# GpSimd's splits of contexts, values and weights placed one per pair of key tiles, each behind a subtraction on VectorE

## The chip, the cores and the metric

One Trainium2 chip, all 8 of its cores. Each core runs the same program on its own 4 of the 32 batch elements, and no core talks to another. The metric is the device time in microseconds of the slowest core.

## The reference, cut to what matters

One decoder layer with the norm behind each part, on `x` of 32 x 56 x 128 and a context of 32 x 1500 x 96:

```python
x = _layernorm(x + _L0_attn_ref(x, Wq, Wk, Wv, Wp, bp))          # causal, 16 heads of 8, 4 groups
x = _layernorm(x + _L0_xattn_ref(x, ctx_768, Wq, Wk, Wv, Wo, bo)) # 8 heads of 64 over 1500 keys
x = _layernorm(x + _L0_ffn_ref(x, gate_w, w_gate, ...))           # 8 experts, top 2, and a shared one
```

The change lies in the cross attention. For each batch element it is `softmax(q k^T / 8) v` over 1500 keys, with q 448 rows (8 heads x 56) and a context of 96 columns. The feed-forward part computes every expert for every row and weighs it by a gate: softmax of 8 logits, the top two of them, divided by their sum.

## The kernel before, in words

Each of the five engines runs one program of its own; semaphores order them. One function, `schedule()`, writes a single list of work items, `SCHEDULE`, and every engine walks that list and does its own part of each item in that order. So the place of an item in the list sets its place in the queue of every engine that takes part in it. An engine never overtakes: an instruction that waits holds up all that stands behind it.

**High and low parts.** TensorE reads fp32r. To keep fp32 accuracy each operand is split: ScalarE copies the raw value to a rounded high part, and another engine subtracts, `lo = raw - hi`. For three kinds of data the subtraction is GpSimd's: `split_ct` (L1061) for a chunk of the transposed context, 96x500, three chunks per batch element; `split_v` (L1067) for the values, 125x384, three parts per batch element; `split_w` (L1073) for a piece of the feed-forward weights, 128x768, nine pieces in all. For the softmax's numerators it is VectorE's: `probs_lo` (L909, the instruction is L912), 125x896, one for each pair of key tiles.

**The main loop** runs over n = 0..3 (batch element) and t = 0..11 (key tile of 125 keys); below, (n, t) is a step. A pair of tiles u = t // 2 is handled like this: `scores` on TensorE (L625 to L627) for both tiles, then at the odd t `exp(n, u)` on ScalarE, twice over the same scores, once into `p_hi` (L796) and once into `p_whole` (L798); two steps later `lo(n, u)` on VectorE makes `p_lo`; then `sums` on TensorE (L640 to L642) multiplies `p_hi` and `p_lo` into the values. `sums(n, t)` waits for `plo_set` at each even t (L634). Meanwhile the row maxima of the next batch element run: `max` (L598 on TensorE, L901 on VectorE) through two banks `ps_a`, so the matmul of one maximum waits until VectorE has reduced the one two before it (L603).

**The end of the loop**, n = 3, also carries the output of the first pair of batch elements and its gate. `logits` gives VectorE two small instructions at (3, 7), then GpSimd raises e to the logits (`logits`, L1081, the instruction is L1084), then VectorE's `gate` runs in three parts: part 0 at (3, 9) waits for that power (`gate_exp`, L964), part 1 stands at (3, 10), and `lo(3, 4)` stands behind both at (3, 11). After the loop come the last sums, and among them `gu` 0 and 1, the first matmuls of the feed-forward part, which wait until all nine weight pieces are split (L653).

**Loads.** SyncE issues the loads in the order of the list. The load of the next context chunk, of the next values or of a later weight piece waits for the split that frees its raw buffer (`load_ct`, `load_v`, `load_w`, L390 to L407).

**Where the splits stand before**: `ct` items at the ends of steps 0, 2, 6 and 8, `v` items at the ends of steps 11, 1 and 5, and `w` items 4 to 8 at (0, 3), (0, 9), (1, 3), (1, 8) and (2, 7), ahead of the `lo` of their step.

Of the kernel before, what the change touches and what calls it, by code (L numbers as in the profile page):

```python
# [17 lines left out]
B = B_ALL // CORES  # L18
# [42 lines left out]
def schedule():  # L61

    plan = []

    def add(*items):
        plan.extend(items)

    def groups(name, p, *gs):
        add(*((name, p, g) for g in gs))

    add(("fill", 11, 0), ("S0k", 0), ("S0q", 0), ("fill", 5, 0), ("prod_qk", 0))
    groups("S1", 0, 0, 1, 2, 3)  # L80
    add(("fill", 3, 0), ("ct", 0, 0), ("S2", 0), ("S0k", 1), ("S3", 0, 0), ("S3", 0, 1), ("S0q", 1), ("S3", 0, 2),
        ("S3", 0, 3))
    groups("S1", 1, 0, 1)
    groups("S4", 0, 0, 1, 2, 3)
    add(("S1", 1, 2), ("fill", 2, 0), ("O", 0), ("S1", 1, 3), ("S5", 0), ("S6", 0), ("stats1", 0), ("S2", 1),
        ("prod_qk", 1), ("x1", 0), ("fill", 3, 0), ("S7", 0), ("S8", 0, 0), ("xq_lo", 0, 0), ("S8", 0, 1),
        ("xq_lo", 0, 1), ("w", 0), ("ct", 0, 1))

    between = {0: [("S3", 1, 0), ("ct", 0, 2)], 1: [("S3", 1, 1)], 2: [("prod_vo", 0)], 3: [("S3", 1, 2), ("v", 0, 0)],
               4: [("w", 1), ("S3", 1, 3)], 5: [("prod_vo", 1)], 6: [("S4", 1, 0), ("S4", 1, 1), ("S4", 1, 2), ("S4", 1, 3)],  # L90
               7: [("v", 0, 1)], 8: [("O", 1), ("w", 2)], 9: [("ct", 1, 0)], 10: [("w", 3)], 11: [("v", 0, 2), ("fill", 2, 2)]}
    for k in range(MAXES):
        add(("max", 0, k), *between.get(k, ()))
    add(("mrow", 0), ("fill", 3, 2))

    paces = {0: (0, 1, 1, 1, 1, 2, 2, 2, 2), 1: (0, 1, 2, 1, 2, 1, 2, 1, 2), 2: (1, 1, 2, 1, 2, 1, 2, 1, 1)}
    lane = {(n, 10): [("mrow", n + 1)] for n in range(B - 1)}  # L100
    lane |= {(0, 0): [("S5", 1)], (0, 2): [("S6", 1), ("stats1", 1)], (0, 4): [("x1", 1)], (0, 5): [("S7", 1)],
             (0, 7): [("S8", 1, 0)], (0, 9): [("xq_lo", 1, 0)],
             (1, 0): [("S8", 1, 1)], (1, 3): [("xq_lo", 1, 1)]}

    after = {(3, 0): [("Y", 0, 0)], (3, 1): [("Y", 0, 1)], (3, 2): [("Y", 0, 2), ("stats2", 0)], (3, 4): [("x2", 0)],
             (3, 5): [("X2T", 0)], (3, 7): [("logits", 0)], (3, 9): [("gate", 0, 0)], (3, 10): [("gate", 0, 1)],
             (3, 11): [("gate", 0, 2)]}
    weights = {(0, 3): 4, (0, 9): 5, (1, 3): 6, (1, 8): 7, (2, 7): 8}
    for n in range(B):
        for t in range(STEPS):  # L110
            add(("scores", n, t))
            if t == 4 and n:
                add(("save", n - 1))
            if t % 2:
                add(("exp", n, t // 2))
            add(*lane.get((n, t), ()))
            if (n, t) in weights:
                add(("w", weights[n, t]))
            if t % 2 and t >= 3:
                add(("lo", n, t // 2 - 1))  # L120
            elif n and t == 1:
                add(("lo", n - 1, USES - 1))
            add(*after.get((n, t), ()))
            if n + 1 < B:
                first, count = sum(paces[n][:t]), sum(paces[n][t:t + 1])
                add(*(("max", n + 1, k) for k in range(first, first + count)))

            if t == 5:
                add(("sums", n, 0))
            if t >= 5 or t < 4 and n:  # L130
                add(("sums", n, t - 4) if t >= 5 else ("sums", n - 1, NT - 4 + t))
            if t == 0 and n < B - 1:
                add(("ct", n + 1, 2 if n else 1))
            if (n, t) == (0, 2):
                add(("ct", 1, 2))
            if t in (6, 8) and n + 2 < B:
                add(("ct", n + 2, (6, 8).index(t)))
            if t == 11 and n + 1 < B:
                add(("v", n + 1, 0))
            if t in (1, 5) and n:  # L140
                add(("v", n, 1 + t // 5))


    def unit(m):
        for name, j in (("gu", m), ("hid", m), ("turn", m - 1), ("split", m - 1), ("down", m - 2)):
            if 0 <= j < PAIRS * UNITS:
                add((name, j))

    add(("lo", B - 1, USES - 1), ("sums", B - 1, 8), ("sums", B - 1, 9), ("gu", 0), ("gu", 1), ("sums", B - 1, 10),
        ("sums", B - 1, 11), ("hid", 0), ("hid", 1), ("save", B - 1), ("turn", 0), ("split", 0), ("gu", 2), ("hid", 2),  # L150
        ("Y", 1, 0), ("turn", 1), ("split", 1), ("Y", 1, 1), ("down", 0), ("Y", 1, 2), ("stats2", 1))
    between = {3: [("x2", 1)], 4: [("X2T", 1)], 5: [("logits", 1)], 7: [("gate", 1, 0)], 8: [("gate", 1, 1)],
               9: [("gate", 1, 2)], 11: [("out", 0)], 12: [("put", 0)]}
    for m in range(3, PAIRS * UNITS + 2):
        unit(m)
        add(*between.get(m, ()))
    add(("out", 1), ("put", 1))
    return plan


SCHEDULE = schedule()
PROLOGUE = SCHEDULE.index(("scores", 0, 0))

# [18 lines left out]
def bass_decoder_layer(nc, x_t, x_n, ctx_n, ctx_t, s_w, s_wp_t, s_bias, x_wqk, x_wvo, gate_w, w_all, consts, out):  # L182
    with ExitStack() as ctx:
# [3 lines left out]
        def bits(ap):  # L187
            return ap.bitcast(F32)
# [10 lines left out]
        def sems(names):  # L199
            return [sem(name) for name in names.split()]  # L200
# [105 lines left out]
        a_full, a_max, b_full, exp_raw, plo_set, pv_done = sems(  # L306
            "a_full a_max b_full exp_raw plo_set pv_done")
# [67 lines left out]
        def w_parts(i):  # L375

            if i < GU_PIECES:
                return [part[:, i * W_PIECE:(i + 1) * W_PIECE] for part in gu_hl]
            first = (i - GU_PIECES) * DOWN_BLOCKS
            return [wd_hl[:, first:first + DOWN_BLOCKS, k, :] for k in range(2)]  # L380

        def w_source(i):
            raw = w_raw[:, i % 2, :]
            return raw if i < GU_PIECES else raw.rearrange("p (b c) -> p b c", c=C)
# [646 lines left out]
        def _(pool):  # L1031
# [22 lines left out]
            def norm_of(item, p):  # L1054
                inverse(norm(item), p)
# [109 lines left out]
```

## Time and profile before

| | us |
|---|---|
| median of 3 runs | 163.85 (163.25 to 164.33) |
| the profiled execution, its own time | 162.68 |
| its span (slowest core, core 3) | 160.9 |
| spans of the 8 cores | 158.5 to 160.9 |
| TensorE busy | 141.2 (88%) |
| VectorE busy | 111.9 (70%) |
| ScalarE busy | 89.3 (56%) |
| GpSimd busy | 61.6 (38%) |
| mean granted TensorE clock of the cores | 0.967 to 0.996 |

The span is counted from the first to the last instruction of one core; the profiled execution's time is 1.78 us longer than the slowest span. Between about 44 and 125 us the main loop runs. Times in the rows below are from the start of a core's own span.

### The profile page before, as it was taken

What the parts mean: (1) busy time and instruction counts of PE and PEld (TensorE: products, weight loads), DVE (VectorE), ACT (ScalarE), POOL (GpSimd) and SP (SyncE); (2) the same over time, 40 slices, a digit from 0 to 9 for tenths busy, and PEclk for the clock granted to TensorE, in tenths of its full rate; (3) what the DMA queues carried; (4) which work ended last, traced back from release to release, by engine and by line L of the source; (5) the groups of instructions that cost most, each with busy time, mean ns of one, the idle gap of its engine ahead of it and who ended that gap; (6) DMA issues with size and microseconds to landing.
All of it is one profiled execution on the core that took longest, in us unless ns stands there. A gap on an engine that the chain in (4) does not pass through costs nothing.

```text
span 160.9 us, 2253 instructions; the slowest of 8 cores (158.5 to 160.9 us)
## 1 busy us (share of the span) xinstructions
PE 141.2 (88%) x759; PEld 105.3 (65%) x759; DVE 111.9 (70%) x231; ACT 89.3 (56%) x157; POOL 61.6 (38%) x68
## 2 busy tenths in 40 slices
PE   6698888897897799998899999999799997999960
PEld 2174636663564587886678878798587775867840
DVE  6457564768189948389997898749747597788552
ACT  3031521885597067879587776676758723444420
POOL 7014003499989421754573802623460001401001
PEclk9999999999999789999999999999999999999998
DMA  6899620055565601310430001300000000000000
GB/s 117 187 222 231 162 78 0 0 144 145 147 112 182 194 5 48 94 52 4 110 128 2 0 0 17 130 0 0 0 4 0 0 0 2 0 2 4 14 0 14
DMA packets 4819, 10.26 MB, mean 64 GB/s; under 512 B 676, under 2 KB 2900, under 8 KB 4808
## 3 DMA queue, kind: packets, MB, share of 16 engines
q1 hardware_dynamic: 4520, 9.68, 23.0%
q10 hardware_dynamic: 288, 0.45, 1.5%
q8 instruction: 6, 0.10, 0.3%
q14 instruction: 5, 0.04, 0.1%
HBM read 10.01 MB, written 0.11 MB: 63 GB/s over the span
## 4 chain that ended last, share of the span: by engine, by line
PE 59%; DVE 26%; DMA 4%; issue 4%; POOL 3%; ACT 2%; POOLq 0%; SPq 0%; DVEq 0%
DVE mx L904 6%; DVE p_lo L912 6%; PE ps_a L604 6%; PE ps_u L640 5%; PE ps_u L642 4%; PE ps_u L641 4%; PE ps_b L625 4%; PE ps_b L626 4%; PE ps_b L627 4%; DMA sw<-in_s_w 4%; DVE r_ln L927 3%; PE ps_b L683 2%; PE ps_a L658 2%; PE ps_a L660 2%; PE ps_a L659 2%
## 5 line engine op out<-in xcount | busy, mean ns | idle before, releaser
L904 DVE TENSOR_REDUCE mx<-ps_a 112x1 f32<-112x500 f32 x48 | 31.1, 672 | 12.9 <-PE ps_a L604 12.7
L912 DVE TENSOR_TENSOR p_lo<-p_whole,p_hi 125x896 fp32r<-125x896 f32 x24 | 32.2, 1346 | 5.5 <-ACT p_whole L798 5.5
L796 ACT ACTIVATE p_hi<-ps_b 125x896 fp32r<-125x896 f32 x24 | 22.1, 920 | 23.3 <-PE ps_b L627 23.1
L604 PE MATMUL ps_a<-ct_hi,xq_hi 96*112 96x500 f32 x48 | 18.7, 416 | 4.1 <-DVE mx L904 3.2
L798 ACT ACTIVATE p_whole<-ps_b 125x896 f32<-125x896 f32 x24 | 21.9, 913 | 0.0
L1070 POOL TENSOR_TENSOR v_lo<-v_raw,v_hi 125x384 fp32r<-125x384 f32 x12 | 13.2, 1100 | 18.3 <-ACT v_hi L708 18.2
L1044 POOL TENSOR_TENSOR rstd<-mv,eps 112x1 f32<-112x1 f32 x6 | 3.2, 538 | 43.7 <-DVE mv L882 43.7
L640 PE MATMUL ps_u<-p_hi,v_hi 125*97 125x448 f32 x48 | 18.4, 383 | 0.2 <-DVE p_lo L912 0.2
L1064 POOL TENSOR_TENSOR ct_lo<-ct_raw,ct_hi 96x500 fp32r<-96x500 f32 x12 | 15.9, 1326 | 6.0 <-ACT ct_hi L708 6.0
L625 PE MATMUL ps_b<-xq_hi,ct_hi 97*125 97x448 f32 x48 | 18.1, 377 | 0.0
L626 PE MATMUL ps_b<-xq_lo,ct_hi 96*125 96x448 f32 x48 | 17.9, 372 | 0.0
L642 PE MATMUL ps_u<-p_hi,v_lo 125*96 125x448 f32 x48 | 17.8, 370 | 0.0
L627 PE MATMUL ps_b<-xq_hi,ct_lo 96*125 96x448 f32 x48 | 17.7, 370 | 0.0
L641 PE MATMUL ps_u<-p_lo,v_hi 125*97 125x448 f32 x48 | 17.7, 370 | 0.0
L604 PEld LDWEIGHTS ps_a<-ct_hi,xq_hi 96*112 96x112 f32 x48 | 8.2, 175 | 9.5 <-issue 7.4
L811 ACT ACTIVATE p_s<-ps_a 112x256 f32<-112x256 f32 x18 | 6.9, 385 | 12.9 <-PE ps_a L660 12.8
L1076 POOL TENSOR_TENSOR gu_lo<-w_raw,gu_hi 128x768 fp32r<-128x768 f32 x6 | 11.2, 1862 | 7.0 <-ACT gu_hi L708 7.0
L683 PE MATMUL ps_b<-wd_hl,v_hi 128*112 128x256 f32 x36 | 10.4, 341 | 0.4 <-DVE v_lo L998 0.4
L625 PEld LDWEIGHTS ps_b<-xq_hi,ct_hi 97*125 97x125 f32 x48 | 9.0, 188 | 2.5 <-ACT xq_hi L708 0.5
L993 DVE SCALAR_TENSOR_TENSOR ct_raw<-ps_a,wt,p_s 112x256 f32<-112x256 f32 x16 | 7.7, 482 | 4.2 <-ACT p_s L811 3.9
L626 PEld LDWEIGHTS ps_b<-xq_lo,ct_hi 96*125 96x125 f32 x48 | 9.2, 191 | 1.0
L627 PEld LDWEIGHTS ps_b<-xq_hi,ct_lo 96*125 96x125 f32 x48 | 9.1, 191 | 0.9
(215 smaller groups left out, 284.5 us busy)
## 6 DMA issues: line engine op xcount, KB each, us to landing
w_raw<-in_w_all SPq DMA_DIRECT2D x9, 384.0 KB, 3.9
ct_raw<-in_ctx_t SPq DMA_DIRECT2D x12, 187.5 KB, 4.6
v_raw<-in_ctx_n SPq DMA_DIRECT2D x4, 562.5 KB
p_whole<-in_x_wqk SPq DMA_DIRECT2D x1, 448.0 KB, 7.7
p_whole<-in_x_wvo SPq DMA_DIRECT2D x1, 448.0 KB, 8.3
sw<-in_s_w ACTq DMA_DIRECT2D x1, 256.0 KB, 6.1
cst<-in_consts ACTq DMA_DIRECT2D x1, 181.5 KB, 3.5
xt<-in_x_t SPq DMA_DIRECT2D x1, 112.0 KB, 3.7
```

The source lines that it names most:

```text
L604: mm(ps_a[k % 2][0:PT, 0:CHUNK], xq_hi[0:CX, n, r * PT:(r + 1) * PT], ct_hi[0:CX, s, chunk * CHUNK:(chunk + 1) * CHUNK], start=True, stop= ...
L625: mm(dst, ct_hi[:, s, keys], xq_hi[:, n, :], start=True, stop=False)
L626: mm(dst, ct_hi[0:CX, s, keys], xq_lo[:, n, :], start=False, stop=False)
L627: ins = mm(dst, ct_lo[:, s, keys], xq_hi[0:CX, n, :], start=False, stop=True)
L640: mm(ps_u[0:CX + 1, 0:XR], v_hi[0:KT, s, t, :], hi, start=(t == 0), stop=False, skip_group_check=True)
L641: mm(ps_u[0:CX + 1, 0:XR], v_hi[0:KT, s, t, :], lo, start=False, stop=False, skip_group_check=True)
L642: ins = mm(ps_u[0:CX, 0:XR], v_lo[0:KT, s, t, :], hi, start=False, stop=(t == NT - 1), skip_group_check=True)
L796: act_f(p_hi[use % 3][0:KT, :, :], src, ACT.Exp, scale=X_SCALE)
L798: act_f(p_raw[use % 2][0:KT, :, :], src, ACT.Exp, scale=X_SCALE).then_inc(exp_raw, 1)
L904: reduce(mx[:, r, chunk:chunk + 1], ps_a[k % 2][0:PT, 0:CHUNK], AX.X, ALU.max).then_inc(a_max, 1)
L912: tt(p_lo[use % 3][0:KT, :, :], p_raw[use % 2][0:KT, :, :], bits(p_hi[use % 3][0:KT, :, :]), ALU.subtract).then_inc(plo_set, 1)
L1064: ptt(ct_lo[:, s, cols], ct_raw[0:CX, c, :], bits(ct_hi[0:CX, s, cols]), ALU.subtract)\
```

## The change

A table `splits` names, for 21 odd steps (n, t), one split each; (0, 0) keeps `ct(1, 1)`. Each split now stands behind the `lo` of its step in the list. A new function, `behind_lo`, makes GpSimd wait until `plo_set` has counted every `lo` that stands ahead of the split in the list. The amount of work is the same; weight pieces 5 to 8 move from n = 0, 1, 2 to n = 2 and 3.

```diff
-    weights = {(0, 3): 4, (0, 9): 5, (1, 3): 6, (1, 8): 7, (2, 7): 8}
+    splits = {(0, 3): ("ct", 1, 2), (0, 5): ("w", 4), (0, 7): ("ct", 2, 0), (0, 9): ("ct", 2, 1), (0, 11): ("v", 1, 0),
+              (1, 1): ("v", 1, 1), (1, 3): ("ct", 2, 2), (1, 5): ("v", 1, 2), (1, 7): ("ct", 3, 0), (1, 9): ("ct", 3, 1),
+              (1, 11): ("v", 2, 0), (2, 1): ("v", 2, 1), (2, 3): ("ct", 3, 2), (2, 5): ("v", 2, 2), (2, 7): ("w", 5),
+              (2, 9): ("w", 6), (2, 11): ("v", 3, 0), (3, 1): ("v", 3, 1), (3, 3): ("w", 7), (3, 5): ("v", 3, 2),
+              (3, 7): ("w", 8)}
...
-            if (n, t) in weights:
-                add(("w", weights[n, t]))
             if t % 2 and t >= 3:
                 add(("lo", n, t // 2 - 1))
             elif n and t == 1:
                 add(("lo", n - 1, USES - 1))
+            if (n, t) in splits:
+                add(splits[n, t])
             add(*after.get((n, t), ()))
...
+            def behind_lo(item):
+
+                place = SCHEDULE.index(item)
+                if place > PROLOGUE:
+                    wait(pool, plo_set, sum(s[0] == "lo" for s in SCHEDULE[:place]))
...
             def split_ct(item, n, c):
                 s, cols = n % 2, slice(c * CHUNK, (c + 1) * CHUNK)
+                behind_lo(item)
                 pool.wait_ge(cthi_set, CHUNKS * n + c + 1)
```

`split_v` and `split_w` get the same line. The rows at the ends of the steps that placed `ct` and `v` items before are gone.

TensorE and VectorE keep their order. GpSimd's queue at the start of the main loop, before (`rstd1` is the norm of the second pair, `x_rows1` a residual for a later part, `gu_lo` a weight piece):

```order
L1044 TENSOR_TENSOR rstd1<-mv1,eps 112x1
L1046 TENSOR_TENSOR rstd1<-rstd1,nhalf 112x1
L1064 TENSOR_TENSOR ct_lo<-ct_raw,ct_hi 96x500
L1076 TENSOR_TENSOR gu_lo<-w_raw,gu_hi 128x768
L1059 TENSOR_TENSOR x_rows1<-x_ln1,bias2 112x128
```

And the same place in the changed kernel:

```order
L1046 TENSOR_TENSOR rstd1<-mv1,eps 112x1
L1048 TENSOR_TENSOR rstd1<-rstd1,nhalf 112x1
L1067 TENSOR_TENSOR ct_lo<-ct_raw,ct_hi 96x500
L1061 TENSOR_TENSOR x_rows1<-x_ln1,bias2 112x128
L1081 TENSOR_TENSOR gu_lo<-w_raw,gu_hi 128x768
```

The weight piece and the residual have changed places.

GpSimd's queue at the end of the main loop, before (`wd_hl` is a weight piece, `rstd0` the norm of the first pair ahead of the feed-forward part, `g8<-euler,g8` the power for the gate):

```order
L1070 TENSOR_TENSOR v_lo<-v_raw,v_hi 125x384 x2
L1076 TENSOR_TENSOR wd_hl<-w_raw,wd_hl 128x6x128
L1070 TENSOR_TENSOR v_lo<-v_raw,v_hi 125x384 x2
L1044 TENSOR_TENSOR rstd0<-mv0,eps 112x1
L1046 TENSOR_TENSOR rstd0<-rstd0,nhalf 112x1
L1070 TENSOR_TENSOR v_lo<-v_raw,v_hi 125x384
L1084 TENSOR_TENSOR g8<-euler,g8 112x8
```

And the same place in the changed kernel:

```order
L1081 TENSOR_TENSOR wd_hl<-w_raw,wd_hl 128x6x128
L1074 TENSOR_TENSOR v_lo<-v_raw,v_hi 125x384 x2
L1046 TENSOR_TENSOR rstd0<-mv0,eps 112x1
L1048 TENSOR_TENSOR rstd0<-rstd0,nhalf 112x1
L1081 TENSOR_TENSOR wd_hl<-w_raw,wd_hl 128x6x128
L1074 TENSOR_TENSOR v_lo<-v_raw,v_hi 125x384
L1081 TENSOR_TENSOR wd_hl<-w_raw,wd_hl 128x6x128
L1089 TENSOR_TENSOR g8<-euler,g8 112x8
```

Two weight pieces, 7 and 8, now stand behind the norm, and piece 8 stands directly ahead of the power.

ScalarE's queue there, before (`u_s` saves the sums of n = 2, `x2t_hi` is the transposed input of the feed-forward part; two `p_` rows are one `exp`, the first shown is `exp(3, 1)`):

```order
L796 ACTIVATE p_hi1<-ps_b1 125x896
L798 ACTIVATE p_whole<-ps_b1 125x896
L708 ACTIVATE u_s<-ps_u 97x8x56
L796 ACTIVATE p_hi2<-ps_b0 125x896
L798 ACTIVATE p_whole<-ps_b0 125x896
L708 ACTIVATE x2t_hi<-side 128x112
L708 ACTIVATE v_hi<-v_raw 125x4x96
L796 ACTIVATE p_hi0<-ps_b1 125x896
L798 ACTIVATE p_whole<-ps_b1 125x896
L796 ACTIVATE p_hi1<-ps_b0 125x896
L798 ACTIVATE p_whole<-ps_b0 125x896
```

And the same place in the changed kernel:

```order
L792 ACTIVATE p_hi1<-ps_b1 125x896
L794 ACTIVATE p_whole<-ps_b1 125x896
L704 ACTIVATE wd_hl<-w_raw 128x6x128
L704 ACTIVATE u_s<-ps_u 97x8x56
L792 ACTIVATE p_hi2<-ps_b0 125x896
L794 ACTIVATE p_whole<-ps_b0 125x896
L704 ACTIVATE v_hi<-v_raw 125x4x96
L704 ACTIVATE x2t_hi<-side 128x112
L792 ACTIVATE p_hi0<-ps_b1 125x896
L794 ACTIVATE p_whole<-ps_b1 125x896
L704 ACTIVATE wd_hl<-w_raw 128x6x128
L792 ACTIVATE p_hi1<-ps_b0 125x896
```

The copy of piece 7 has come ahead of `u_s` and `exp(3, 2)`, and the copy of piece 8 stands between `exp(3, 3)` and `exp(3, 4)`.

## Rows read from the trace of the kernel before

**Rows 1.** Page: busy times; the chain by engine; the group of L912; weight loads

```profile
PE 141.2 (88%) x759; PEld 105.3 (65%) x759; DVE 111.9 (70%) x231; ACT 89.3 (56%) x157; POOL 61.6 (38%) x68
...
PE 59%; DVE 26%; DMA 4%; issue 4%; POOL 3%; ACT 2%; POOLq 0%; SPq 0%; DVEq 0%
...
L912 DVE TENSOR_TENSOR p_lo<-p_whole,p_hi 125x896 fp32r<-125x896 f32 x24 | 32.2, 1346 | 5.5 <-ACT p_whole L798 5.5
...
w_raw<-in_w_all SPq DMA_DIRECT2D x9, 384.0 KB, 3.9
```

**Rows 2.** Waits, 45 to 130 us, core 3: us in total, times, longest

```profile
PE ps_a L604 <- DVE mx L904: 2.6, 4, 1.2
...
PE ps_u L640 <- DVE p_lo L912: 0.2, 1, 0.2
```

**Rows 3.** Timeline of VectorE, core 3: start, duration, what

```profile
49.50 3.01 DVE L912 TENSOR_TENSOR p_lo<-p_whole,p_hi 125x896 fp32r<-125x896 f32 x1
...
74.25 2.16 DVE L912 TENSOR_TENSOR p_lo<-p_whole,p_hi 125x896 fp32r<-125x896 f32 x1
```

**Rows 4.** Timeline of GpSimd, core 3

```profile
26.56 0.46 POOL L1059 TENSOR_TENSOR x_rows<-x_ln,bias 112x128 f32<-112x128 f32 x1 [0.52 <-DVE x_ln L886]
...
49.72 1.84 POOL L1076 TENSOR_TENSOR gu_lo<-w_raw,gu_hi 128x768 fp32r<-128x768 f32 x1
...
73.62 1.85 POOL L1076 TENSOR_TENSOR wd_hl<-w_raw,wd_hl 128x768 fp32r<-128x768 f32 x1 [2.51 <-ACT wd_hl L708]
...
77.37 1.25 POOL L1064 TENSOR_TENSOR ct_lo<-ct_raw,ct_hi 96x500 fp32r<-96x500 f32 x1
```

**Rows 5.** Timeline of TensorE, core 3; in brackets the idle time before

```profile
53.24 1.04 PE L604 MATMUL ps_a<-ct_hi,xq_hi 96*112 96x500 f32 x2 [1.22 <-DVE mx L904]
...
77.15 0.45 PE L604 MATMUL ps_a<-ct_hi,xq_hi 96*112 96x500 f32 x1 [0.64 <-DVE mx L904]
```

**Rows 6.** Windows, core 3: PE, PEld, DVE, ACT, POOL busy; granted clock; DMA

```profile
52.00:56.00 4.00, 2.64 (x9) 1.98 (x9) 3.94 (x6) 0.00 (x0) 2.02 (x2) 0.78 0.68 201
```

**Rows 7.** Windows, core 4, the same columns

```profile
48.00:52.00 4.00, 2.94 (x8) 2.14 (x9) 3.87 (x4) 3.17 (x6) 4.00 (x4) 0.69 0.57 184
```

**Rows 8.** Spans and mean granted clocks, cores 3, 4 and 7

```profile
core 3: 160.9 us, clock 0.987
core 4: 159.3 us, clock 0.977
...
core 7: 160.0 us, clock 0.985
```

**Rows 9.** Tile p_lo, cores 3, 4, 7: ns min/median/max, first and last start

```profile
L912 DVE TENSOR_TENSOR p_lo<-p_whole,p_hi x24: 1058/1090/3006, 46.8 to 124.5; 125x896 fp32r<-125x896 f32 x24
...
L912 DVE TENSOR_TENSOR p_lo<-p_whole,p_hi x24: 1058/1090/2999, 46.7 to 122.9; 125x896 fp32r<-125x896 f32 x24
...
L912 DVE TENSOR_TENSOR p_lo<-p_whole,p_hi x24: 1058/1089/3017, 47.5 to 123.7; 125x896 fp32r<-125x896 f32 x24
```

**Rows 10.** Timeline of ScalarE, core 3: a weight copy and the save of n = 2

```profile
99.92 0.84 ACT L708 ACTIVATE wd_hl<-w_raw 128x768 fp32r<-128x768 f32 x1
...
112.97 0.55 ACT L708 ACTIVATE u_s<-ps_u 97x448 f32<-97x448 f32 x1
```

**Rows 11.** Timeline of VectorE, core 3, end of the main loop

```profile
113.88 1.08 DVE L912 TENSOR_TENSOR p_lo<-p_whole,p_hi 125x896 fp32r<-125x896 f32 x1
...
119.31 1.09 DVE L912 TENSOR_TENSOR p_lo<-p_whole,p_hi 125x896 fp32r<-125x896 f32 x1 [1.12 <-ACT p_whole L798]
120.32 0.15 DVE L965 TENSOR_REDUCE g<-g 112x1 f32<-112x8 f32 x1
...
122.12 1.09 DVE L912 TENSOR_TENSOR p_lo<-p_whole,p_hi 125x896 fp32r<-125x896 f32 x1 [0.39 <-ACT p_whole L798]
```

**Rows 12.** Timeline of GpSimd, core 3: the power for the gate

```profile
118.26 1.65 POOL L1084 TENSOR_TENSOR g<-euler,g 112x8 f32<-112x8 f32 x1 [0.87 <-DVE g L959]
```

**Rows 13.** Timeline of TensorE's weight loads, core 3: the sums behind `lo(3, 4)`

```profile
123.27 0.16 PEld L640 LDWEIGHTS ps_u<-p_hi,v_hi 125*97 125x97 f32 x1 [0.35 <-DVE p_lo L912]
```

More of the change, by code:

```diff
@@ L131, in schedule @@
                 add(("sums", n, t - 4) if t >= 5 else ("sums", n - 1, NT - 4 + t))
[L132 to L141, printed above, removed]
+            if (n, t) == (0, 0):
+                add(("ct", 1, 1))
     def unit(m):
@@ L1068, in split_v @@
                 s, tiles = n % 2, slice(part * V_TILES, (part + 1) * V_TILES)
+                behind_lo(item)
                 pool.wait_ge(vhi_set, V_PARTS * n + part + 1)
@@ L1074, in split_w @@
                 hi, lo = w_parts(i)
+                behind_lo(item)
                 pool.wait_ge(w_hi_set, i + 1)
```

## The prediction

> **What bounds the kernel now.** I read the page first. TensorE is busy for 88% of the span and holds 59% of the chain that ended last; VectorE holds 26% of it, GpSimd 3%, ScalarE 2% [rows 1]. So time is won where TensorE stands still or where VectorE holds it up, and hardly by freeing GpSimd or ScalarE.
>
> The waits tell where TensorE stands still in the main loop: four times for a maximum on VectorE, 2.6 us together, and once for 0.2 us for the subtraction `p_lo`; no row has it waiting for ScalarE there [rows 2]. The timelines tell why. `p_lo` takes 1.09 us at the median and 1.346 in the mean, so 24 of them hold about 24 x 0.256 = 6.1 us of stretching [rows 1, 9]. The worst took 3.01 us at 49.50, while GpSimd began a weight split at 49.72 that ran 1.84 us; the next took 2.16 at 74.25, behind a weight split of 1.85 us begun at 73.62 [rows 3, 4]. A maximum stands behind each of them on VectorE, and a matmul of TensorE behind that: the waits of 1.22 us at 53.24 and 0.64 at 77.15 [rows 5]. So the two engines shut each other out, and 2.8 of the 6.1 us reach TensorE.
>
> Clocks matter too. Core 3 had a granted clock of 0.78 at 52 to 56 us, just behind that wait; core 4 had 0.69 at 48 to 52 [rows 6, 7]. From the first `p_lo` to the end core 3 took 160.9 - 46.8 = 114.1 us, core 4 112.6 and core 7 112.5 [rows 8, 9]. So the low clock of core 3 cost about 1.6 us, and that of core 4 nothing: it fell where TensorE would have waited for VectorE anyway.
>
> **The change, part by part.**
>
> *The first stall, at 49.50 us.* Behind `ct(1, 2)` GpSimd now has the small residual (0.46 us [rows 4]) and not the weight piece, which waits for `lo(0, 1)`. `p_lo` then loses 49.72 - 49.50 = 0.22 us to the split in hand and at most 0.46 to the residual, where it lost 3.01 - 1.09 = 1.92 [rows 3, 4, 9]. It ends 1.24 us earlier, as much as the whole wait of 1.22 us [rows 5]. Gain 1.2 us where the clock was full; on core 3 its 1.6 us of low clock as well, if that came from the wait; on core 4 something between 0 and 1.2, since a half-speed TensorE was there the later one: I take 0.3, near the lower end, as its low clock cost nothing.
>
> *The second, at 74.25.* The weight split there is replaced by a context split of 1.25 us [rows 4]. Its copy stands in the same place of ScalarE's queue, behind `exp(1, 1)`, and the new wait, for `lo(1, 0)`, is long over. So it meets the same `p_lo`: begun at 73.62 or a little sooner, it ends by 74.87 and holds `p_lo` up for 0 to 0.62 us, where 1.07 were lost. That is 0.45 to 1.07 us earlier, against a wait of 0.64 [rows 3, 5]. Gain 0.6.
>
> *The other waits.* The 0.2 us for `p_lo` goes [rows 2], since the two splits around it are now a pair of tiles apart. The two small waits left, 2.6 - 1.22 - 0.64 = 0.74 us together, are mostly of the order of maxima on VectorE, which stays. `ct(3, 2)` moves from (2, 0) to (2, 3) and its 1.25 us may meet `lo(2, 1)`, undisturbed now: -0.3 to +0.6 us, taken as 0.
>
> *Pieces 5 and 6* come at (2, 7) and (2, 9). The first stands where piece 8 stood; the second follows a subtraction, with nothing of TensorE's behind it. 0.
>
> *Piece 7 at (3, 3).* Its copy, 0.84 us, now comes ahead of `u_s` at 112.97 [rows 10], so `exp(3, 2)` and the first sums of n = 3 start later; TensorE waits for the second norm at that time, which hides it but for about 0.1. The split itself is ready at 112.97 + 0.84 + 0.1 = 113.9, and `lo(3, 1)` starts at 113.88 [rows 11]: a coin toss. 0 us if `lo` is first; if not, `lo` ends near 116.8 and its sums wait 0.6 us. I take 0.2, nearer the lower end because `lo` stands ready behind a short instruction. The Trainium skill (page "SBUF — State Buffer", section "Who interferes with whom") has a rule that speaks against this change: whichever of a VectorE instruction with two SBUF inputs and a GpSimd instruction that reads SBUF is issued first keeps the shared ports to its end. By that rule waiting for the last `lo` does not keep a split clear of the next one, and with the split first the term is 0.6 and the sum 0.4 higher. The stretched rows agree with the rule.
>
> *Piece 8 at (3, 7)* is the term that decides. GpSimd's queue now has it directly ahead of the power for the gate, and VectorE's `gate` parts 0 and 1 wait for that power with `lo(3, 4)` queued behind them. Now: the power runs from 118.26 for 1.65 us and is over before VectorE wants it at 120.32 [rows 11, 12]. After: piece 8's copy stands behind `exp(3, 3)`, which ended when `lo(3, 3)` was released, just before 119.31. So the copy ends near 119.2 + 0.84 = 120.0; `lo(3, 3)` holds GpSimd out until 119.31 + 1.09 = 120.4; the split (1.84) ends at 122.2; the power at 122.2 + 1.65 = 123.85. Gate parts 0 and 1 take 122.12 - 120.32 - 0.39 = 1.41 us, so `lo(3, 4)` starts at 125.25 where it started at 122.12, and ends at 126.35. The sums behind it were already waiting 0.35 us for it when they started at 123.27 [rows 10 to 13]. Loss 3.1 us; 2.8 if the split needn't wait for `lo(3, 3)`. TensorE has nothing else to do: `gu` stands behind those sums.
>
> *The clock behind that stall.* A wait of 1.22 us was followed by a low clock that cost 1.6 on one core and nothing on others. A stall of 3 us is longer than any in the loop now. 0 to 1.6 us; I take 1.0, above the middle for that reason.
>
> *Loads.* SyncE's loads keep their kinds and wait for the same splits; those of pieces 7 and 8 are now issued behind the splits of 5 and 6, the first of which follows the copy at 99.92 [rows 10] and the second a pair later, so near 103 and 107 (estimates). They land 3.9 us later [rows 1], some 6 and 8 us before their copies at 112.97 and 119.2. 0, with that cover. The waits for `plo_set` themselves: a split's copy on ScalarE comes behind the `exp` after the `lo` that it waits for, so the wait is mostly over when the copy is. 0 to TensorE.
>
> **The sum**, against the profiled execution (162.68 us: span 160.9 and 1.78 around it; the median of the runs shown, 163.85, is 1.17 above it):
> core 7: 160.0 - 1.2 - 0.6 - 0.2 + 0.2 + 3.1 + 1.0 = 162.3.
> core 4: 159.3 - 0.3 - 0.6 - 0.2 + 0.2 + 3.1 + 1.0 = 162.5.
> core 3: 161.6 if its low clock goes, 162.5 if it comes early as on core 4.
> The slowest core goes from 160.9 to 162.5, +1.6; by the profiled execution 164.3 us, at the runs' level 163.85 + 1.6 = 165.5 us. I predict 165.5.
>
> **The rivals.**
> 1. *Faster: VectorE sets the pace everywhere*, so that all 6.1 us of stretching come back: -6.1 + 3.1 + 1.0 = -2.0, 161.9 us. It decides if TensorE's waits for VectorE in the loop, now 2.8 us, really stand for more than 4.1. For it: VectorE is busy 3.94 of 4 us at 52 to 56 [rows 6]. Against it: most stretched subtractions have no wait of TensorE behind them [rows 2]. 0.08.
> 2. *The tail costs its 3.1 us and nothing follows*: no low clock, `lo(3, 1)` first. 160.0 - 2.0 + 3.1 = 161.1 on core 7, +0.2 to +1.1 on the slowest: about 164.5 us. For it: some cores kept a full clock behind the stall at 49 us. 0.27.
> 3. *The waits don't separate the engines*: the splits meet the next `lo` as before, `ct(3, 2)` and piece 7 collide at full price. Gains 0.6, losses 3.1 + 1.0 + 0.6 = 4.7, and with the clock's upper end up to 5.3: +4.1 to +4.7 on core 7, which is +3.2 to +3.8 on the slowest, near 167.4. For it: no new wait binds at 74.25. Against it: the pile-up of two at 49.50 does go. 0.13.
> 4. The forecast, 164.8 to 166.6 by the bounds of the clock and of core 4's gain: 0.52.
>
> **Numbers.** About 1% is what a measurement of this kernel can tell from no change, 1.64 us here: 162.2 and 165.5 are the borders. The forecast straddles the upper one (0.33 slower, 0.19 same), rival 2 lies within, with a little below (0.04), rival 3 above, rival 1 below with a little within (0.01). Together faster 0.11, same 0.43, slower 0.46. The range leaves out most of rival 1 and the upper end of rival 3: 163.4 to 167.6.
>
> **What would show it.** In the changed profile: the `p_lo` behind the first pair near 1.1 to 1.8 us, not 3.0, and the wait near 52 us gone; the longest `p_lo` below 2.2; their mean near 1.2 us; the power for the gate starting about 2 us after `lo(3, 3)` started, right behind a weight split; a wait of TensorE of about 3 us for `p_lo`, the longest of the loop, at the fifth pair of n = 3; and a granted clock below 1 in the window behind it. Wrong if the power still ends before VectorE's gate is due, if TensorE's wait there is under 1.5 us, or if VectorE's stalls in n = 1 and 2 shrink by more than TensorE's waits did.

## The result, and the profile after

The changed kernel takes 164.84 us (median of 20 runs, 163.5 to 166.88); the kernel before, in the same rounds, 163.55 us (161.93 to 164.81). The ratio is 1.0077, 95% interval 1.0045 to 1.011: slower by 0.8%, so within the 1% that was set as no change. Here and below a median counts every run, a ratio only those that did not fall into a slower state, and the profiles of e4 and e9 are of runs in that state. The profiled execution is a late one: 165.77 us, span 164.0, because on core 3 the first `p_lo` starts at 49.6 us where it started at 46.8 before [rows 9]. That start varies from core to core and from run to run, so the comparison below begins at the first `p_lo` of each core.

The page of the changed kernel: busy times, the chain by engine, the group of `p_lo`, weight loads.

```profile
PE 143.8 (88%) x759; PEld 106.5 (65%) x759; DVE 108.1 (66%) x231; ACT 89.4 (55%) x157; POOL 65.0 (40%) x68
...
PE 58%; DVE 16%; POOL 9%; DMA 6%; ACT 4%; issue 4%; POOLq 0%; SPq 0%; DVEq 0%
...
L908 DVE TENSOR_TENSOR p_lo<-p_whole,p_hi 125x896 fp32r<-125x896 f32 x24 | 28.3, 1178 | 4.7 <-ACT p_whole L794 4.6
...
w_raw<-in_w_all SPq DMA_DIRECT2D x9, 384.0 KB, 3.4
```

Beside [rows 1], `p_lo` fell from 32.2 to 28.3 us and its mean from 1346 to 1178 ns: the change does part the two engines. VectorE's share of the chain fell from 26% to 16% and GpSimd's rose from 3% to 9%. 3.9 us of stretching are gone, and yet the kernel is no faster. The waits of core 3, 45 to 133 us (engine, line and what it waited for: us in total, times, longest), say where they were given back.

```profile
PEld ps_u L636 <- DVE p_lo L908: 3.4, 1, 3.4
DVE g L961 <- POOL g L1089: 3.3, 1, 3.3
PE ps_u L636 <- DVE p_lo L908: 3.0, 1, 3.0
...
PE side L527 <- DVE x_ln L882: 1.1, 1, 1.1
...
PE ps_a L600 <- DVE mx L900: 0.5, 1, 0.5
```

TensorE's 2.6 us of waits for maxima [rows 2] have shrunk to one of 0.5; in their place stands one wait of 3.0 us for one `p_lo`, and right above it VectorE's wait of 3.3 us for GpSimd's `g`. The timelines of core 3 show that place. VectorE (start, duration, what, in brackets the idle time before):

```profile
52.29 1.36 DVE L908 TENSOR_TENSOR p_lo<-p_whole,p_hi 125x896 fp32r<-125x896 f32 x1
...
73.82 1.42 DVE L908 TENSOR_TENSOR p_lo<-p_whole,p_hi 125x896 fp32r<-125x896 f32 x1
...
112.20 1.08 DVE L908 TENSOR_TENSOR p_lo<-p_whole,p_hi 125x896 fp32r<-125x896 f32 x1
114.97 1.87 DVE L908 TENSOR_TENSOR p_lo<-p_whole,p_hi 125x896 fp32r<-125x896 f32 x1
117.79 1.09 DVE L908 TENSOR_TENSOR p_lo<-p_whole,p_hi 125x896 fp32r<-125x896 f32 x1 [0.61 <-ACT p_whole L794]
122.23 0.16 DVE L961 TENSOR_REDUCE g<-g 112x1 f32<-112x8 f32 x1 [3.34 <-POOL g L1089]
...
123.68 1.09 DVE L908 TENSOR_TENSOR p_lo<-p_whole,p_hi 125x896 fp32r<-125x896 f32 x1
```

GpSimd of the same core, end of the main loop:

```profile
112.28 2.71 POOL L1081 TENSOR_TENSOR wd_hl<-w_raw,wd_hl 128x768 fp32r<-128x768 f32 x1 [0.44 <-ACT wd_hl L704]
114.95 0.95 POOL L1074 TENSOR_TENSOR v_lo<-v_raw,v_hi 125x384 fp32r<-125x384 f32 x1
118.63 1.96 POOL L1081 TENSOR_TENSOR wd_hl<-w_raw,wd_hl 128x768 fp32r<-128x768 f32 x1 [2.73 <-ACT wd_hl L704]
120.55 1.65 POOL L1089 TENSOR_TENSOR g<-euler,g 112x8 f32<-112x8 f32 x1
```

And TensorE:

```profile
121.23 0.36 PE L637 MATMUL ps_u<-p_lo,v_hi 125*97 125x448 f32 x1
121.43 0.37 PE L638 MATMUL ps_u<-p_hi,v_lo 125*96 125x448 f32 x1
124.83 0.45 PE L636 MATMUL ps_u<-p_hi,v_hi 125*97 125x448 f32 x1 [3.03 <-DVE p_lo L908]
125.11 0.38 PE L637 MATMUL ps_u<-p_lo,v_hi 125*97 125x448 f32 x1
...
125.67 0.58 PE L636 MATMUL ps_u<-p_hi,v_hi 125*97 125x448 f32 x1
126.04 0.58 PE L637 MATMUL ps_u<-p_lo,v_hi 125*97 125x448 f32 x1
```

Read across the three: `lo(3, 3)` ends at 118.88; piece 8's split runs to 120.59; the power starts behind it, at 120.55, and ends at 122.20; VectorE's gate starts at 122.23; `lo(3, 4)`, queued behind the gate, at 123.68; the sums at 124.83. Before, the power had ended 0.4 us ahead of the gate's turn [rows 11, 12]. From 125.67 matmuls follow each other every 0.37 us where it was 0.20 ahead of the stall: the clock has fallen. Windows of core 3, columns as in [rows 6]:

```profile
120.00:124.00 4.00, 1.80 (x9) 1.21 (x7) 1.57 (x9) 3.25 (x4) 2.19 (x2) 1.00 0.00 0
124.00:128.00 4.00, 3.17 (x9) 2.46 (x10) 2.73 (x7) 0.25 (x1) 0.00 (x0) 0.67 0.00 0
```

Cores 6 and 7 had their low clock early and none behind the stall. Windows of core 6:

```profile
52.00:56.00 4.00, 4.00 (x14) 3.19 (x13) 2.15 (x4) 0.59 (x1) 2.55 (x2) 0.60 0.41 97
124.00:128.00 4.00, 2.99 (x14) 2.35 (x15) 3.30 (x8) 0.91 (x3) 0.00 (x0) 1.00 0.00 0
```

Cut at three starts of `p_lo`, each core's span falls into stretch A (first `p_lo` to `lo(3, 3)`), B (`lo(3, 3)` to `lo(3, 4)`) and C (from there to the end). In us, worked out from the timelines of VectorE and the spans:

| | A | B | C | sum |
|---|---|---|---|---|
| before, seven cores | 70.95 | 2.81 | 38.8 | 112.5 |
| before, core 3 (low clock at 52 to 56) | 72.52 | 2.81 | 38.8 | 114.1 |
| after, cores 0 to 5 (low clock behind the stall) | 68.2 | 5.90 | 40.35 | 114.45 |
| after, cores 6 and 7 (low clock at 52 to 56) | 69.6 | 5.89 | 38.8 | 114.35 |

So the loop gained 2.75 us, the tail lost 3.09, and the clock took 1.5 more: +1.9 on seven cores, but only +0.3 on core 3, which had already paid for a low clock before. A kernel's time is that of its slowest core, which may be why the medians stand only 1.29 us apart. This last step is argued from one profile of each kernel, and not shown.

### The profile page after: what moved, and what is told of

Same layout as the page of the kernel before. It is cut to its first block, busy times and chain, and to the rows that moved or that the text cites. A ratio compares the mean times of both kernels' runs of the same rounds, so it can differ in the third digit from the quotient of the medians.

```text
span 164.0 us, 2274 instructions; the slowest of 8 cores (159.9 to 164.0 us)
## 1 busy us (share of the span) xinstructions
PE 143.8 (88%) x759; PEld 106.5 (65%) x759; DVE 108.1 (66%) x231; ACT 89.4 (55%) x157; POOL 65.0 (40%) x68
## 4 chain that ended last, share of the span: by engine, by line
PE 58%; DVE 16%; POOL 9%; DMA 6%; ACT 4%; issue 4%; POOLq 0%; SPq 0%; DVEq 0%
PE ps_u L636 5%; PE ps_u L638 5%; PE ps_a L600 5%; PE ps_u L637 5%; PE ps_b L621 4%; PE ps_b L622 4%; PE ps_b L623 4%; DMA sw<-in_s_w 4%; DVE r_ln L923 3%; PE ps_a L654 2%; PE ps_b L679 2%; POOL gu_lo L1081 2%; DMA w_raw<-in_w_all 2%; PE ps_a L655 2%; PE ps_a L656 2%
## 5 line engine op out<-in xcount | busy, mean ns | idle before, releaser
L908 DVE TENSOR_TENSOR p_lo<-p_whole,p_hi 125x896 fp32r<-125x896 f32 x24 | 28.3, 1178 | 4.7 <-ACT p_whole L794 4.6
L1067 POOL TENSOR_TENSOR ct_lo<-ct_raw,ct_hi 96x500 fp32r<-96x500 f32 x12 | 17.1, 1429 | 16.6 <-ACT ct_hi L704 16.4
L1074 POOL TENSOR_TENSOR v_lo<-v_raw,v_hi 125x384 fp32r<-125x384 f32 x12 | 13.9, 1156 | 11.4 <-ACT v_hi L704 11.2
L807 ACT ACTIVATE p_s<-ps_a 112x256 f32<-112x256 f32 x18 | 6.9, 385 | 17.5 <-PE ps_a L656 17.4
L1081 POOL TENSOR_TENSOR gu_lo<-w_raw,gu_hi 128x768 fp32r<-128x768 f32 x6 | 11.8, 1960 | 7.0 <-ACT gu_hi L704 7.0
L636 PEld LDWEIGHTS ps_u<-p_hi,v_hi 125*97 125x97 f32 x48 | 7.9, 164 | 5.4 <-DVE p_lo L908 3.4
L688 PE MATMUL ps_a<-warm 128*128 128x512 bf16 x24 | 9.2, 536 | 1.3 <-POOL warm L1029 1.3
```

The costliest lines, as they stand in the source:

```text
L636: mm(ps_u[0:CX + 1, 0:XR], v_hi[0:KT, s, t, :], hi, start=(t == 0), stop=False, skip_group_check=True)
L908: tt(p_lo[use % 3][0:KT, :, :], p_raw[use % 2][0:KT, :, :], bits(p_hi[use % 3][0:KT, :, :]), ALU.subtract).then_inc(plo_set, 1)
```

## The experiments

The kernel before took 163.2 and 163.1 us in the two groups of runs. Stretches A, B and C are those above.

### e1_power_first: the power ahead of piece 8

In the changed kernel, at (3, 7) alone, the logits with their power come ahead of the split.

```diff
+            if (n, t) == (3, 7):
+                add(*after[n, t])
             if (n, t) in splits:
                 add(splits[n, t])
-            add(*after.get((n, t), ()))
+            if (n, t) != (3, 7):
+                add(*after.get((n, t), ()))
```

> The changed kernel with one swap: at step (3, 7) the gate's logits and their power come ahead of weight piece 8 in the list. Intervals of one core are counted as A, from the first p_lo to lo(3, 3); B, from lo(3, 3) to lo(3, 4); C, from lo(3, 4) to the end. Before the change, core 0: 71.0, 2.8 and 38.8 us; after it: 68.2, 5.9 and 40.4. Theory 1 (the gain lies in A and is whole; the loss is the power waiting behind piece 8, and the low clock behind that stall): A stays 68.2, B returns to 2.8, C to 38.8, so about 2.8 us less than before the change, ratio to before 0.983. Rival (VectorE's subtractions only get their stretching at another place: piece 8 now holds up lo(3, 4) or lo(3, 5) in full): B 4.6 or C 40, ratio 0.995 to 1.0.

Measured: 162.35 us (160.51 in the three of six runs that the ratio counts), ratio 0.988 (0.978 to 0.998). A 68.2, B 3.80, C 38.8, sum 110.8 on seven cores. Both losses hang on that one place in GpSimd's queue: 2.1 of the 3.1 us of B return, and with them all of C's 1.5. The 1.0 us missing in B was not expected. GpSimd, core 0:

```profile
113.82 1.65 POOL L1092 TENSOR_TENSOR g<-euler,g 112x8 f32<-112x8 f32 x1 [1.36 <-DVE g L958]
115.43 1.85 POOL L1084 TENSOR_TENSOR wd_hl<-w_raw,wd_hl 128x768 fp32r<-128x768 f32 x1
```

VectorE, core 0:

```profile
115.70 0.16 DVE L965 RECIPROCAL g<-g 112x1 f32<-112x1 f32 x1
115.89 1.42 DVE L966 TENSOR_SCALAR g<-g 112x8 f32<-112x8 f32 x1
117.35 0.17 DVE L969 MAX8 g<-g 112x8 f32<-112x8 f32 x1
```

The TENSOR_SCALAR on eight columns took 1.42 us and ended 0.03 after the split. In the changed kernel, where GpSimd is idle at that point, the same instruction took 0.23 (its row is in the last section). The split now hurts the gate directly, 1.2 us, instead of the power. The Trainium skill (page "SBUF — State Buffer", section "Who interferes with whom") says that `tensor_scalar` can, when its operands meet certain conditions, enter a mode in which VectorE takes the ports that it shares with GpSimd, and that whichever comes first then shuts the other out for its whole instruction. These rows agree.

### e2_no_waits: the new order without its waits

```diff
                 place = SCHEDULE.index(item)
-                if place > PROLOGUE:
+                if place < 0:
                     wait(pool, plo_set, sum(s[0] == "lo" for s in SCHEDULE[:place]))
```

> The changed kernel's order, without its new waits for plo_set. Theory 1 (the new order parts the splits from one another; the waits are over before the copies on ScalarE are, so they bind nowhere): as the changed kernel, ratio to before 1.005 to 1.011, A 68.2 us. Rival 2 (it is the waits that keep the splits clear of the subtractions): p_lo is stretched as before, mean 1.3 us or more, A 69.5 to 71 us, ratio 1.014 to 1.025.

Measured: 164.79 us, ratio 1.012 (1.004 to 1.019); A 68.15 on five cores, 69.6 on the three with an early low clock; B 5.90; C 40.3 to 41.5 on the five, 38.7 on the three. The tile `p_lo`, core 0 (ns least, median, most; first and last start):

```profile
L908 DVE TENSOR_TENSOR p_lo<-p_whole,p_hi x24: 1058/1085/1871, 48.3 to 124.5; 125x896 fp32r<-125x896 f32 x24
```

That is the changed kernel, down to the longest `p_lo`; the C of 41.4 and 41.5 on cores 1 and 4 is a longer low clock (last section). In the new order the added waits hold nothing back: all that the change does comes from where the splits stand.

### e3_waits_only: the waits in the old order

The kernel before with `behind_lo(item)` at the head of its three splits, its order kept.

```diff
             def split_w(item, i):
                 hi, lo = w_parts(i)
+                behind_lo(item)
                 pool.wait_ge(w_hi_set, i + 1)
```

> The kernel before with the new waits and its old order. Theory 1 (the order is what parts the splits): as before, A 71.0, B 2.8, C 38.8 us, p_lo 1.35 us in the mean. Rival 2 (the waits part them): p_lo 1.2 us in the mean, A 68 to 69.5.

Measured in a single run, so without an interval: 160.71 us; A 70.12 on six cores, 0.83 less than before (0.5 of it by `lo(1, 2)`), B 2.81, C 38.8. Where one split stood in time, the wait helps. GpSimd and VectorE, core 0, at the second stall:

```profile
72.34 3.36 POOL L1085 TENSOR_TENSOR wd_hl<-w_raw,wd_hl 128x768 fp32r<-128x768 f32 x1 [2.52 <-ACT wd_hl L708]
...
72.91 1.08 DVE L912 TENSOR_TENSOR p_lo<-p_whole,p_hi 125x896 fp32r<-125x896 f32 x1
```

Held behind `lo(1, 0)`, the split came too late to be first; it was the one stretched (3.36 us, 1.85 in [rows 4]) and `p_lo` took 1.08 where it took 2.16 [rows 3]. The first stall stayed as it was (`p_lo` 3.01 us again). I had expected no effect at all, so that was a miss: the waits are idle in the new order, not in every order.

### e4_piece8_late: one late piece in the old kernel

The kernel before, with piece 8 alone moved from (2, 7) to (3, 7).

```diff
-    weights = {(0, 3): 4, (0, 9): 5, (1, 3): 6, (1, 8): 7, (2, 7): 8}
+    weights = {(0, 3): 4, (0, 9): 5, (1, 3): 6, (1, 8): 7}
...
+            if (n, t) == (3, 7):
+                add(("w", 8))
             add(*after.get((n, t), ()))
```

> The kernel before with one move: weight piece 8 goes from (2, 7) to (3, 7), behind lo and ahead of the logits. Theory 1: B grows by 3.1 us and C by 1.5 (a low clock behind the stall), A stays 71.0 or falls by some tenths: ratio 1.025 to 1.030. Rival (the end of the loop has slack that takes part of it, and the changed kernel's loss came from pieces 5 to 7 too): ratio 1.00 to 1.012.

Measured: 168.49 to 172.26 us in four runs, of which one, 168.93, can be set against 163.2 before. That is a ratio of 1.035 with no interval, above the 1.025 to 1.030 expected, so the stretches are taken, from a run of 171.75 us: A 70.95 on five cores, B 5.90 on all eight, C 40.1 to 41.6. GpSimd and TensorE, core 0:

```profile
118.52 2.02 POOL L1078 TENSOR_TENSOR wd_hl<-w_raw,wd_hl 128x768 fp32r<-128x768 f32 x1 [2.69 <-ACT wd_hl L710]
120.50 1.64 POOL L1086 TENSOR_TENSOR g<-euler,g 112x8 f32<-112x8 f32 x1
...
124.78 0.51 PE L642 MATMUL ps_u<-p_hi,v_hi 125*97 125x448 f32 x1 [3.02 <-DVE p_lo L914]
```

The stall of 3.02 us and the loss of 3.09 in B come from this one move, with no other part of the change. Here three cores paid for a low clock twice (A 72.5 and C 40.3 to 41.6), which no core did in the profile of the changed kernel.

### e5_piece4_only: one early piece in the old kernel

The kernel before, with piece 4 alone moved from (0, 3) to (0, 5).

```diff
-    weights = {(0, 3): 4, (0, 9): 5, (1, 3): 6, (1, 8): 7, (2, 7): 8}
+    weights = {(0, 5): 4, (0, 9): 5, (1, 3): 6, (1, 8): 7, (2, 7): 8}
```

> The kernel before with one move: weight piece 4 goes from (0, 3) to (0, 5), so that the short residual and no weight piece stands behind ct(1, 2) on GpSimd. Theory 1 (the first stall goes by this alone): the second p_lo takes 1.4 us instead of 3.0, A falls by 1.45 us to 69.5 where the clock is full and stays 71.0 where it falls at the wait for the first pair's norm; B 2.8, C 38.8. As the slowest core is often one of the latter, the time is lower by 0 to 1.5 us, ratio 0.991 to 1.0. Rival (other moves of the change are needed for it, as GpSimd's queue is only late by another instruction): A 70.9 on all cores, ratio 1.0.

Measured: 161.63 us, ratio 0.990 (0.986 to 0.994). On four cores A 69.3, sum 110.9; on the four with a low clock at 48 to 56 us, A 70.7, sum 112.3. From the first `p_lo` to the third it takes 6.69 us at full clock, against 8.14 before, and 8.2 on the other four. So the first stall is worth 1.45 us by itself where the clock stays up, and there nothing where it falls. A as a whole gained 1.65, over half of what the change gains there.

### e6_filled_stall: the same stall with TensorE busy in it

In the changed kernel, 13 matmuls of 512 columns that compute nothing of use stand ahead of the sums that wait.

```diff
-    add(("lo", B - 1, USES - 1), ("sums", B - 1, 8), ("sums", B - 1, 9), ("gu", 0), ("gu", 1), ("sums", B - 1, 10),
+    add(("lo", B - 1, USES - 1), ("fill", 13, 0), ("sums", B - 1, 8), ("sums", B - 1, 9), ("gu", 0), ("gu", 1), ("sums", B - 1, 10),
```

> The changed kernel with 13 idle matmuls of 512 columns into an unused bank of TensorE ahead of the sums that wait for lo(3, 4), some 2.8 us of work in a stall of 3.0. Theory 1 (the 1.5 us in C are the low clock that follows the stall): the clock stays at 1.00 in the windows there, C falls from 40.4 to 38.9 us, B stays 5.9: 1.5 us less than the changed kernel, ratio to before 0.998 to 1.001. Rival (C is longer because the work behind the stall is bunched on VectorE and ScalarE, not for the clock): C stays 40.4, ratio 1.008.

Measured: 164.05 us, ratio 1.0076 (1.003 to 1.012). A 68.2 on five cores, B 5.9 and C 38.8 on all eight. Windows of core 0:

```profile
120.00:124.00 4.00, 3.83 (x18) 1.70 (x17) 2.35 (x10) 3.01 (x3) 1.40 (x1) 1.00 0.00 0
124.00:128.00 4.00, 3.96 (x19) 3.08 (x20) 2.85 (x8) 0.77 (x2) 0.00 (x0) 1.00 0.00 0
```

The stall is as long, the clock stays at 1.00, and C is back at 38.8: the 1.5 us in C were the clock's. But the time did not follow, and my ratio of 0.998 to 1.001 was a miss. Cores 1, 4 and 7 had their low clock early; core 1 in windows:

```profile
52.00:56.00 4.00, 4.00 (x15) 3.31 (x14) 2.23 (x4) 0.07 (x1) 2.04 (x2) 0.64 0.53 141
```

Those three take 114.3 us from the first `p_lo`, as in the changed kernel, and the others 112.9. As long as some cores pay early, sparing the rest the late payment leaves the slowest core where it is.

### e8_pieces_spread: no weight split in n = 3

In the changed kernel, pieces 7 and 8 go to (2, 7) and (2, 9), and 5 and 6 become second splits at (0, 11) and (1, 11).

```diff
-              (1, 11): ("v", 2, 0), (2, 1): ("v", 2, 1), (2, 3): ("ct", 3, 2), (2, 5): ("v", 2, 2), (2, 7): ("w", 5),
-              (2, 9): ("w", 6), (2, 11): ("v", 3, 0), (3, 1): ("v", 3, 1), (3, 3): ("w", 7), (3, 5): ("v", 3, 2),
-              (3, 7): ("w", 8)}
+              (1, 11): ("v", 2, 0), (2, 1): ("v", 2, 1), (2, 3): ("ct", 3, 2), (2, 5): ("v", 2, 2), (2, 7): ("w", 7),
+              (2, 9): ("w", 8), (2, 11): ("v", 3, 0), (3, 1): ("v", 3, 1), (3, 5): ("v", 3, 2)}
+    second = {(0, 11): ("w", 5), (1, 11): ("w", 6)}
...
+            if (n, t) in second:
+                add(second[n, t])
```

> The changed kernel with weight pieces 5 and 6 as a second split at (0, 11) and (1, 11), where VectorE has no maxima, and 7 and 8 at (2, 7) and (2, 9); no piece stands in n = 3. Theory 1: the whole gain without the loss: A 68.0 to 68.2, B 2.8, C 38.8, 109.8 us from the first p_lo on, ratio 0.975 to 0.988. Rival (two splits in one pair of tiles collide with lo(0, 5), lo(1, 0) or lo(1, 5) and the gain goes): A 69 to 71, ratio 0.99 to 1.0.

Measured: 160.51 us, ratio 0.984 (0.979 to 0.989). A 68.5, B 2.80, C 38.8, sum 110.1 on seven cores; core 2, with an early low clock, 111.5. The loop's gain stays but for 0.3, and the tail's loss is gone. By `lo(1, 0)` e8 is 0.48 us behind the changed kernel (core 0). `lo(0, 5)` and `lo(1, 0)` are not stretched there (1.09 and 1.07 us), so it is not the collision of the rival; piece 5's copy now stands ahead of the queries' on ScalarE, which was not tested by itself.

### e9_lo00_behind_norm: the first subtraction behind the norm

The kernel of e8, with `lo(0, 0)` moved to (0, 4), behind the first normalisation, for whose `rstd` GpSimd and then TensorE wait.

```diff
-            if t % 2 and t >= 3:
+            if (n, t) == (0, 4):
+                add(("lo", 0, 0))
+            if t % 2 and t >= 3 and (n, t) != (0, 3):
                 add(("lo", n, t // 2 - 1))
```

> As the kernel with the pieces spread, and lo(0, 0) stands at (0, 4) behind the norm x1 of the second pair on VectorE, where it stood at (0, 3) ahead of it. It tells what the low clock at 48 to 56 us comes from. Theory (lo(0, 0) shuts out the norm's short GpSimd instruction, 1.53 us instead of 0.19, TensorE waits 1.06 us for the norm, and on some cores the clock falls there): the wait goes, no core shows a low clock at 48 to 56, and all cores take the same time from then on; the slowest core gains 1.4 us or more over the kernel with the pieces spread, ratio 0.965 to 0.98. Rival (the low clock comes from elsewhere or the wait only moves to lo(0, 1)): some cores still show it, ratio as the kernel with the pieces spread.

Measured: 159.5 us, ratio 0.976 (0.970 to 0.982), the lowest here. The stretches are from a run of 163.44 us, whose core 2 began its first `p_lo` only at 52.5 us: A 67.5, B 2.80, C 38.8, sum 109.1 on all eight cores. A can't be set beside that of e8, since the first `p_lo` itself starts later: 1.56 us behind the norm's statistics, 0.66 in the other kernels. Counted from those statistics e8 takes 110.1 + 0.66 and e9 109.1 + 1.56 us, the same. GpSimd, core 1:

```profile
45.39 0.19 POOL L1050 TENSOR_TENSOR rstd<-mv,eps 112x1 f32<-112x1 f32 x1 [0.51 <-DVE mv L882]
```

And TensorE, core 1:

```profile
48.51 0.45 PE L604 MATMUL ps_a<-ct_hi,xq_hi 96*112 96x500 f32 x1 [0.87 <-DVE mx L904]
```

`rstd` takes 1.53 us in the changed kernel (at 49.18, core 3), where the first `p_lo` (49.57 to 50.65) shuts it out, and TensorE's wait of 1.06 us for `x_ln` follows. Here that wait is gone, and one of 0.87 for a maximum has come up: the time was moved, not won. What differs is the clock: at 48 to 56 us all eight cores have 1.00, and their sums lie within 0.13 us, while one core of e8 paid 1.4. One core in one profile is too few to show that the moved wait caused this. Whether e9 is the faster of the two is not settled, as their intervals overlap.

## Why the prediction was right or wrong

**The time.** 165.5 was predicted, 1.65 above the runs shown; 164.84 was measured, 1.29 above the runs beside it. It lies in the range, 0.66 us (0.4%) below the number. Of the three outcomes "same" came about, with 0.43, where "slower" had 0.46.

**Piece 8, the term that decides: as predicted.** The working has `lo(3, 4)` 125.25 - 119.31 = 5.94 us behind `lo(3, 3)`; it was 5.89, a loss of 3.09 for the 3.1 predicted. e4 makes it alone, e8 takes it away whole and e1 takes away 2.1 of it. One sign was written wrongly: the list of signs has the power "about 2 us" after `lo(3, 3)`, while the working gives 122.2 - 119.31 = 2.9; it was 120.55 - 117.79 = 2.76.

**Piece 7: the size met, the way to it not.** 0.2 was taken, 0.16 measured (`lo(3, 0)` to `lo(3, 3)`, 7.53 us before and 7.69 after). The toss went to `lo(3, 1)`, 1.08 us unhindered, but its split, held up to 2.71 us, pushed the next values' split onto `lo(3, 2)`, which took 1.87. Whether that made the 0.16, or the copy ahead of `exp(3, 2)`, stays open: in e8 `lo(3, 2)` still took 1.65, and yet the 0.16 was gone (7.51 on core 0).

**The waits: 0, right in the new order** (e2). e3's gain in the old order belongs to another kernel.

**The first stall, mis-sized.** 1.2 us, measured 1.45 at full clock (8.14 to 6.69 between the first and the third `p_lo`; e5 gives the same). For core 4's case 0.3 was taken; cores 6 and 7 show 0 (8.25). The second stall: 0.6, measured 0.51 (`lo(1, 1)` to `lo(1, 2)`, 3.98 and 3.47 on core 3).

**The other waits, the step that failed in the loop.** "The two small waits left ... are mostly of the order of maxima on VectorE, which stays", and only 0.2 was counted. The rest of the loop gained 0.97 us. Four rows of the kernel before, core 3, were passed over. VectorE, GpSimd (two), TensorE:

```profile
81.91 4.35 DVE L912 TENSOR_TENSOR p_lo<-p_whole,p_hi 125x896 fp32r<-125x896 f32 x2
...
81.39 1.84 POOL L1076 TENSOR_TENSOR wd_hl<-w_raw,wd_hl 128x768 fp32r<-128x768 f32 x1 [2.77 <-ACT wd_hl L708]
83.19 2.11 POOL L1064 TENSOR_TENSOR ct_lo<-ct_raw,ct_hi 96x500 fp32r<-96x500 f32 x1
...
93.47 0.45 PE L604 MATMUL ps_a<-ct_hi,xq_hi 96*112 96x500 f32 x1 [0.28 <-DVE mx L904]
```

The first row is two subtractions ("x2") with 2.2 us of stretching, more than the 1.9 of the worst single one: one beside piece 7's split, the other beside the context split queued directly behind it. The change takes piece 7 from that place and puts a pair of tiles between two splits. Looking for the longest single `p_lo` missed it. From (1, 2) on, n = 1 gained 0.5 us, and the wait at 93.47 went as well. About 0.6 us of the 2.93 gained in all stand in no wait of TensorE: the waits that went (1.22, 0.64, 0.18 and 0.28) sum to 2.32. The prediction had a sign for this: it would be wrong if VectorE's stalls in n = 1 and 2 shrank by more than TensorE's waits did. They did: the `p_lo` there took 17.4 us before and 14.2 after (core 3), 3.2 less, while 1.10 us of waits went (0.64, 0.18 and 0.28). That these `p_lo` made the rest of the gain is argued from the rows; no run moved piece 7 alone.

**The clock behind the stall: direction right, size 1.5 for 1.0** (C, e6).

**Core 4's sum, the step that failed between the cores.** "core 4: 159.3 - 0.3 - 0.6 - 0.2 + 0.2 + 3.1 + 1.0" adds a late low clock to a core that has an early one: +3.2. Cores 6 and 7, that case after, show no late one, and stand at +1.9. That is no rule, as in e4, with the first stall in place, core 0 had an early low clock (0.74 at 48 to 52 us) that cost nothing (A 70.98) and a late one that cost 1.5 (C 40.36). Nor did core 7's sum (+2.3) hold: -2.93 + 0.16 + 3.09 + 1.53 = +1.85 on core 0. The forecast came near the time in part by luck: the loop's gain was underestimated by 0.9 us and the clock's cost by 0.5, and the two errors have opposite signs.

**A row read too simply.** "The stretched rows agree with the rule", that whichever is issued first keeps the ports, holds for the row at 74.25. The one at 49.50 does not agree by its starts: `p_lo` stood ahead of the split at 49.72, which yet ran its 1.84 us unhindered [rows 3, 4]. The last section has two more of the kind.

**The rivals.** Rival 1 falls: 3.9 of the 6.1 us of stretching went, and 2.9 reached TensorE. Rival 2's time (164.5) is the nearest, but its mechanism fell on six cores of eight. Rival 3 falls with the `p_lo` at 52.29 (1.36 us) and 73.82 (1.42).

What stays open is which cores take the low clock early and which late; no run was made to tell.

## What to carry to other kernels

Where a long auxiliary instruction is moved in an in-order queue, look first for the short one that it now precedes and for who waits for that: here 1.96 us of splitting ahead of a power of 1.65 cost 3.1 us and a clock drop. Two engines that shut each other out are parted by where their work stands, and a wait only helps if it binds; measure the two apart. And judge a change by stretches of each core, since the slowest core's time mixes late starts and low clocks with it.

## What the runs showed that was not expected

**Tiny instructions are shut out too.** e1's TENSOR_SCALAR, 112x8, took 1.42 us beside a split; the same in the changed kernel, core 3:

```profile
122.62 0.23 DVE L963 TENSOR_SCALAR g<-g 112x8 f32<-112x8 f32 x1
```

The reductions and reciprocals on eight columns or one, beside the same split, kept their 0.16 us.

**A split can be shut out by a `p_lo` that has not started by the record.** GpSimd and VectorE, changed kernel, core 3:

```profile
49.18 1.53 POOL L1046 TENSOR_TENSOR rstd<-mv,eps 112x1 f32<-112x1 f32 x1 [0.51 <-DVE mv L878]
...
89.27 2.45 POOL L1074 TENSOR_TENSOR v_lo<-v_raw,v_hi 125x384 fp32r<-125x384 f32 x1 [1.04 <-ACT v_hi L704]
...
49.57 1.08 DVE L908 TENSOR_TENSOR p_lo<-p_whole,p_hi 125x896 fp32r<-125x896 f32 x1
...
88.66 1.26 DVE L900 TENSOR_REDUCE mx<-ps_a 112x1 f32<-112x500 f32 x2 [0.63 <-PE ps_a L600]
89.84 1.08 DVE L908 TENSOR_TENSOR p_lo<-p_whole,p_hi 125x896 fp32r<-125x896 f32 x1
```

The values' split started 0.57 us before `p_lo`, needs 0.93 alone (0.93 at 76.11), and yet ended at 91.72, 0.8 us behind `p_lo`. `rstd` at 49.18 is the same case: it takes 0.19 us beside a reduction alone (e9), began 0.39 us before `p_lo`, and ended 0.06 us behind it. So by these records an earlier start did not win: the start given for a two-input subtraction seems not to be the time from which it keeps GpSimd out. In both rows a reduction was still running ahead of it on VectorE. That `p_lo` has taken hold by then is the likely reading; no run separates it from a late start inside GpSimd.

**A power does not shut `p_lo` out to its recorded end.** In the kernel before it ran from 118.26 to 119.91 [rows 12], and the `p_lo` that began at 119.31 took 1.09 us [rows 11].

**A low clock cost much the same early and late**, 1.4 to 1.6 us on most cores that paid, although the stalls in front of it were 1 and 3 us long. It cost 2.6 where it lasted longer: core 1 of e2 (C 41.36) has 0.71, 0.50 and 0.94 in the three windows of 4 us from 120 to 132, core 0 (C 40.31) 0.96, 0.61 and 1.00. And it cost nothing on core 4 of the kernel before [rows 7], with A at 70.96.
